# A kernel of one attention and six local-attention layers: order of its transfers changed in three places

**Profile.** One profiled execution on the slowest core, in us unless ns is written; L12 is line 12 of the kernel. 1 busy time (PEld: TensorE's weight loads), 2 busy tenths in 40 slices (PEclk: granted clock), 3 DMA queues, 4 the chain that ended last, 5 costly groups with the idle time before them and its releaser, 6 DMA issues.

```text
span 911.1 us, 30489 instructions; the slowest of 8 cores (900.6 to 911.1 us)
## 1 busy us (share of the span) xinstructions
PE 736.7 (81%) x10528; PEld 467.9 (51%) x10528; DVE 575.9 (63%) x974; ACT 565.8 (62%) x1132; POOL 375.3 (41%) x333
## 2 busy tenths in 40 slices
PE   2938888775789788889998989888898888888884
PEld 1513333333455555556565656655565556565662
DVE  3826575405577657567776777766786677667652
ACT  0304555665567557557878777677766777677642
POOL 9403122123445436335554454534554354434330
PEclk9758999997799889889999999999998999999897
DMA  3265000002466546446445564546544465434420
GB/s 92 76 112 158 2 2 2 2 2 84 137 184 167 133 104 165 122 122 179 135 141 144 144 184 130 146 124 169 151 129 134 131 178 139 120 91 127 112 66 13
DMA packets 90637, 103.64 MB, mean 114 GB/s; under 512 B 10868, under 2 KB 80500, under 8 KB 90228
## 3 DMA queue, kind: packets, MB, share of 16 engines
q1 hardware_dynamic: 90488, 101.69, 41.1%
HBM read 24.06 MB, written 1.55 MB: 28 GB/s over the span
## 4 chain that ended last, share of the span: by engine, by line
PE 27%; issue 12%; ACT 11%; DMA 10%; DVE 8%; SPq 5%; POOL 3%; ACTq 1%; DVEq 0%; POOLq 0%
PE pqk L1180 5%; DMA vb<-va 5%; PE pattn L1236 3%; PE pscore L1210 3%; DMA swp<-raw 3%; PE pqk L1189 3%; PE pqk L1255 3%; SPq L724 2%; ACT sq L1049 2%; DMA rinv<-rinvc 2%; PE px L1255 2%; POOL rot L818 2%; DVE swp L896 1%; ACT rinvc L1065 1%; POOL prob L822 1%
## 5 line engine op out<-in xcount | busy, mean ns | idle before, releaser
L818 POOL TENSOR_TENSOR rot<-rot,swp 128x640 f32<-128x640 f32 (+5 forms) x96 | 145.1, 1511 | 147.1 <-DVE swp L896 144.4
L822 POOL TENSOR_TENSOR prob<-prob,rec 128x320 f32<-128x320 f32 (+2 forms) x96 | 114.0, 1188 | 219.6 <-DVE rec L925 219.6
L907 DVE SCALAR_TENSOR_TENSOR qkn<-rinv,rot 128x640 f32<-128x640 f32 (+5 forms) x96 | 90.6, 944 | 72.7 <-DMA rinv<-rinvc 36.9
L411 ACT ACTIVATE a_work<-a_pS 128x544 f32<-128x544 f32 x128 | 76.1, 623 | 88.9 <-PE a_pS L455 88.1
L896 DVE TENSOR_TENSOR swp<-swp,table 128x640 f32<-128x640 f32 (+5 forms) x96 | 92.4, 962 | 45.1 <-DMA swp<-raw 44.8
L1236 PE MATMUL pattn<-probt,va 64*64 64x32 f32 x1856 | 72.8, 229 | 35.9 <-DMA vb<-va 34.9
L1236 PEld LDWEIGHTS pattn<-probt,va 64*64 64x64 f32 x1856 | 62.0, 138 | 77.0 <-issue 77.0
L1045 ACT ACTIVATE raw<-pqk,scales 128x320 f32<-128x320 f32 (+5 forms) x96 | 49.9, 520 | 73.5 <-PE pqk L1180 70.2
L355 DVE TENSOR_REDUCE a_halfmax<-a_pG 128x1 f32<-128x512 f32 x102 | 66.3, 687 | 45.4 <-PE a_pG L438 44.2
L1189 PE MATMUL pqk<-sq,consts 128*64 128x320 f32 (+5 forms) x384 | 73.7, 458 | 23.5 <-ACT sq L1049 21.9
L1180 PE MATMUL pqk<-x_high,wqk_high 128*128 128x320 f32 (+5 forms) x192 | 74.1, 386 | 18.3 <-DVE x_low L851 6.8
(11 more groups left out here) (156 smaller groups left out, 1620.1 us busy)
## 6 DMA issues: line engine op xcount, KB each, us to landing
swp<-raw SPq DMA_DIRECT2D x112, 160.0 KB
rinv<-rinvc SPq DMA_DIRECT2D x112, 160.0 KB, 2.9
vb<-va SPq DMA_DIRECT2D x52, 192.0 KB, 3.0
raw_w<-in_w_qk SPq DMA_DIRECT2D x48, 128.0 KB, 2.7
vb<-va SPq DMA_DIRECT2D x32, 128.0 KB, 2.6
raw_w<-in_w_v SPq DMA_DIRECT2D x24, 128.0 KB, 2.8
wo<-in_w_oB SPq DMA_DIRECT2D x24, 128.0 KB, 2.5
swp<-raw SPq DMA_DIRECT2D x16, 192.0 KB
```

The source lines that it names most:

```text
L411: nc.scalar.activation(prob[:, n % NPROB, :].rearrange("p (c n) -> p c n", c=C), chunks((pS0, pS1)[n % 2]), ACT.Exp, scale=SCALE_A).then_i ...
L818: nc.gpsimd.tensor_tensor(rot[:, u % 2, :, 0:n], rot[:, u % 2, :, 0:n], swp[:, u % 2, :, 0:n], ALU.add).then_inc(rotated, 1)
L822: nc.gpsimd.tensor_tensor(prob_view(u), prob_view(u), by_column(rec, u), ALU.mult).then_inc(prob_ready, 1)
L907: nc.vector.scalar_tensor_tensor(qkn[:, q:k + 1:k - q, lo:hi], rinv[:, u % 2, :, 0:n], 1e12, rot[:, u % 2, :, 0:n], ALU.min, ALU.mult).the ...
```

**Starting point.**

- median of 3 runs: 911.94 us (911.93 to 914.01)
- profiled execution: 912.68 us, span 911.1 us (slowest core, the others 900.6 to 909.8)
- busy share: PE 81%, DVE 63%, ACT 62%, POOL 41%, DMA queue 41%
- granted TensorE clock: 0.928 over the run; 0.50 from 60 to 76 us, 0.90 from 270 to 340, 1.00 from 410 to 520
- PE waits before L1236 (values), for vb<-va: 34.9 us over the run
- chain that ended last: PE 27%, issue 12%, ACT 11%, DMA 10%, DVE 8%, SPq 5%

**Task.**

```python
xn = layernorm(x)                                   # x: (4, 1024, 128)
# branch A: one attention, 16 heads of 8, rope, softmax over all keys, then causal zeroing
q, k, v = rope(xn @ wq.T), rope(xn @ wk.T), xn @ wv.T
coefs = where(causal, softmax(q @ k.T / sqrt(8)), 0)
a = (coefs @ v) @ wo.T
# branch B: six layers; 16 heads of 64, windows of 32 that see the window before
for i in range(6):
    x = local_attention(shift_tokens(x), Wqkv[i], q_scale[i], k_scale[i], Wo[i]) + x   # l2norm, rotary
    x = ffn(shift_tokens(x), ln_g[i], ln_b[i], W1[i], b1[i], W2[i], b2[i]) + x
out = x_in + a + b
```

**Modification.** The stack transfers of groups 2 and 3 are issued behind group 0's shifts instead of ahead of them. Each move from va to vb is issued one slot earlier, in the first half's case with tiles 1 and 2 and the ends all in the chunk's second slot. The steps of inverting branch A's denominators go from slots 4 to 24 to slots 72 to 94 (the last layer's units begin at slot 80). The work and the sizes of the transfers stay.

```diff
--- before.py
+++ after.py
@@ -268,9 +268,8 @@
             part_to_stacks(1, 0, group_heads(0))
             part_to_dram(2)
             part_to_stacks(2, 0, group_heads(0))
-            for g in range(1, NG):
-                for part in range(3):
-                    part_to_stacks(part, g, group_heads(g))
+            for part in range(3):
+                part_to_stacks(part, 1, group_heads(1))
 
             shift = qs[SHIFT_ROW:SHIFT_ROW + 1, :].rearrange("a (i g n) -> a g i n", g=NG, n=W)
             for g in range(NG):
@@ -279,6 +278,9 @@
                     sp.dma_start(shift[:, g, i, 0:FULL * P], negmt[FULL * i:FULL * (i + 1), :]).then_inc(m_in, 16)
                 sp.dma_start(shift[:, g, :, FULL * P:W], negmt[GROUP * FULL:MAXIMA, :]).then_inc(m_in, 16)
                 if g == 0:
+                    for later in range(2, NG):
+                        for part in range(3):
+                            part_to_stacks(part, later, group_heads(later))
                     load_next(sp)
 
         @block.gpsimd
@@ -608,7 +610,9 @@
             sem(n) for n in ("den_out", "den_in", "inv_ready", "inv_out", "inv_in", "a_normed"))
         block = ctx.enter_context(nc.Block())
 
-        DEN_OUT, DEN_IN, DEN_INVERT, INV_OUT, INV_IN, A_NORMALISE = 4, 5, 7, 9, range(10, 10 + 4 * NG, 4), range(12, 12 + 4 * NG, 4)
+        LAST_LAYER = C * NP * (L - 1)
+        DEN_OUT, DEN_IN, DEN_INVERT, INV_OUT = LAST_LAYER - 8, LAST_LAYER - 6, LAST_LAYER - 4, LAST_LAYER - 2
+        INV_IN, A_NORMALISE = (range(LAST_LAYER + n, LAST_LAYER + n + 4 * NG, 4) for n in (0, 2))
         HALF = P // 2
         HALVES_OF_X = ((0, HALF, 0), (HALF, P, 1))
         LAST_SLOT = NU + 8
@@ -761,15 +765,15 @@
                 spread(s)
                 invert_denominators(s)
                 f, at = s // NP, s % NP
+                if at == 0:
+                    move_tile(f, 0, 0)
                 if at == 1:
-                    move_tile(f, 0, 0)
                     move_tile(f, 0, 1)
-                if at == 2:
                     move_tile(f, 0, 2)
                     move_ends(f, 0)
-                if 3 <= at < 6:
-                    move_tile(f, 1, at - 3)
-                if at == 6:
+                if 2 <= at < 5:
+                    move_tile(f, 1, at - 2)
+                if at == 5:
                     move_ends(f, 1)
                 if s == 2:
                     for part in range(PARTS):
```

**Outcome.** New time over old: 0.9698, so faster.

The whole change took 883.69, 885.66 and 890.71 us, against 911.94 us before: ratio 0.9698, 95% interval 0.9624 to 0.9773, or 27.5 us less. (The median of its first four executions, 897.32 us, has two in which the cores of one die ran at a lower clock, and isn't used.) In a second measurement it took 885.20 us, ratio 0.9696 (0.9666 to 0.9725). The prediction was 880 us, between 867 and 893.

The account below looks back on a forecast made before the run. At the changed places TensorE waits for transfers with no engine at a limit; elsewhere it is busy 80 to 90%. 912 - 9 - 20 - 7 + 4 = 880 us, 8 times in 10 between 867 and 893.

Parts of the forecast that it names:

- The first shifts: Before the first score: with the stacks of groups 2 and 3 behind the shifts, issues start near 55.8 us; 9 us saved.
- The collision of spreads and moves: Slots 10, 14, 18 and 22, which issued both spreads and move_ends: spreads in the last layer, moves sooner, 20 us back.
- The moves a slot sooner: Rest of the run: every move a slot sooner recovers 7 us of the 12 us of vb waits.
- Given back: Four spreads in the last layer ahead of the next swap, and three moves in one slot: cost 4 us.
- The rival of the forecast: Swap and rinv transfers, with hardly any slack, are delayed; freed microseconds become VectorE waits: 915 us; chance of slower 0.03.

**Why the forecast of the total held, and which term did not.**

The cause of most of the gain: before, each of the four 272 KB transfers that spread the inverse denominators over the lanes was issued just ahead of the last move of a half of the values, and held it until TensorE ran dry, because the spread moved its packets mostly three or four at a time, for about 5 us, where 16 DMA engines are there. TensorE waited 5.7, 3.4, 6.9 and 3.1 us, and around the end of each wait its granted clock fell to 0.50 for 7 to 10 us. The slots (one unit's step of the pipeline, 6 to 7 us as a rule) behind them took 12.35, 10.66, 13.61 and 10.27 us, against 6 to 7 us afterwards. With the inversion alone sent to the last layer the kernel ran at 0.9773 of before (interval 0.9745 to 0.9801), or 20.7 us less, and the longest wait for vb fell from 6.9 to 2.3 us.

- **The first shifts, forecast at 9 us.** The forecast read that the shifts' data was ready 3.6 us before SyncE came to issue it, because 24 later transfers stood ahead, and that the queue would be empty. Right: the wait fell from 14.80 to 4.94 us, and the first score came 9.6 us sooner, 2.9 us by the earlier issue and 6.7 us by a faster landing. Alone this part ran at 0.9914 (0.9887 to 0.9941), 7.8 us less, so that 2 of the 9.9 us saved in the trace don't reach the end. Where those are lost isn't settled; in its profiled execution some were lost in slots 11 and 80, which took 2.2 and 3.2 us more.
- **The collision of spreads and moves, forecast at 20 us.** The forecast said that sending the spreads to the last layer would free the last moves. Right, with the coincidence of slots read from the program and the 5.72 us wait from the timeline. With only the denominators' steps moved, slots 11 to 24 take 23.2 us less, nearly all of the 24.5 us that the whole change gains there. That is more than the 19.1 us of the four waits. The forecast left out the granted clock, which rose from 0.89 to 0.98 between 290 and 430 us. It also said that no engine was at a limit at the places it changed: the 16 DMA engines were 92% busy from 296 to 300.3 us and 95% from 62 to 70 us. But the same bytes in another shape took most of the wait away, so that it was not their volume that set it.
- **The moves a slot sooner, forecast at 7 us: this term failed.** It took the 12 us of short vb waits in the rest of the run, up to 2.3 us each, and counted over half of them as time. With the moves put back to their old slots and the rest kept, the kernel took 883.12 us, with them sooner 885.20 us. The 14.4 us of vb waits went, but TensorE's waits for qkn (the q and k that VectorE makes for the scores) rose from 19.7 to 26.4 us and those for xb (VectorE's stream for the feed-forward part) from 3.5 to 10.3 us, in one profiled execution of each. So a wait for vb of under 2.3 us in this pipeline was time in which VectorE's chain was not ready either. Whether three moves in one slot also slowed that chain no run shows. Only where the spreads stay in their old place are the sooner moves worth something: alone they ran at 0.9835 (0.9780 to 0.9889), a second way out of the same collision.
- **Given back, forecast at 4 us.** Close in size, and right in one of its two causes: the spreads in the last layer stand ahead of the next unit's swap (the transfer of the rotary's partner rows), VectorE waits 7.84 us behind the first one, and slot 82 takes 10.80 us instead of 4.44 (5.6 and 8.01 us in a second profiled execution). With the spreads left out altogether, the kernel ran at 0.9647 (0.9625 to 0.9670), about 4.7 us under the whole change, though the two intervals overlap. The other cause, three moves in one slot, had no part in it: with the moves put back slot 82 still takes 9.77 us.
- **The rival of the forecast**, that every freed microsecond turns into a wait of VectorE (915 us), held for the sooner moves and for nothing else: of the 14.4 us of TensorE's vb waits that they removed, 13.5 us came back as its waits for what VectorE makes.

The forecast, 880 us, was 4 to 5 us low, and that it came so close is in part luck. Its 7 us for the moves were not there at all. The shifts gave 1.2 us less than forecast. The inversion in the last layer, with what it gives back, brought 20.7 us where the forecast had 16 (20 less 4), and this made up for most of the miss.

The forecast had no reason why a 272 KB transfer costs its followers 4 us and more. The runs gave it: the spread's one transfer reads four rows, 32 times each, and mostly has three or four packets under way at once, for 4.8 to 5.2 us. What was issued behind it landed late; in the whole change the queue ends with two microseconds in which the digits of the DMA engines' busy share are 2 and 3. As four transfers of one row over 32 lanes, the same bytes in the same slots of the kernel before brought 0.9789 (0.9750 to 0.9829), 19 us without moving anything, and the packets took 1.7 to 2.4 us with up to 14 to 18 under way; in the whole change they brought 0.9623 (0.9596 to 0.9649). The Trainium skill states in "DMA: Bandwidth & Descriptors", section "Why a DMA increments its semaphore by 16 and not by 1", that a transfer uses the largest number of engines, up to 16, that divides the slowest dimension of both its sides: four for a source of four rows. The trace agrees (three or four of the spread's packets under way at once), and so does the split. The same page, section "Queues, rings and completion order", says that a semaphore's count from an engine lands only after that engine's earlier writes; behind the first spread the values could start only 7.25 us after the last move's issue, where the moves' median from issue to landing is 3.0 us, which agrees.

**What to carry to other kernels.**

When a wait on a transfer is much longer than that transfer's usual landing time, look at what was issued just ahead of it on the same queue, and at the first dimension of that transfer's source: a broadcast of four rows over 128 lanes was better issued one row at a time here, though the four issues took SyncE 1.93 to 2.84 us instead of 0.58. Moving such a transfer changes who waits behind it; changing its shape cut the wait in both places, from 5.72 to 2.61 us and from 7.84 to 2.57 us. Count also what a long wait does to the granted clock behind it. And count short waits as time only where no other chain ends within the same microsecond: 14.4 us of them, in pieces of up to 2.1 us, were worth nothing here, since VectorE's chain was not ready either.

**What the runs showed of the hardware that was not expected.**

- A 272 KB transfer from four rows to 128 lanes held the transfer behind it by over 4 us; as four transfers of 68 KB it did not (the values started 2.7 us after the last move's issue instead of 7.25 us).
- That transfer had mostly three or four packets of 2176 bytes under way at once and took 4.8 to 5.2 us in the kernel before; as four transfers there, up to 14 to 18 at once and 1.7 to 2.4 us.
- The stack transfers of the first attention kept only about half of the 16 DMA engines busy too, and the small shifts behind them landed 6.7 us later than on an idle queue.
- SyncE now and then takes over 1 us for a single issue, with or without a spread ahead: behind the spread two weight loads took 1.33 and 1.62 us, and with the spreads left out the second of them took 1.68 us.
